# A selective-scan block with experts: scan tiles of 4 states x 32 rows, drives in SBUF, B and C through DRAM scratch

### Which function is being tuned?

```python
x = x + mixer(layernorm(x))      # x: 4 x 1024 tokens, 128 wide, f32; 8 heads of 16
x = x + experts(layernorm(x))    # 8 experts, 128 -> 256 -> 128, top 2 gated

# mixer, per head: 32 inner channels, 16 states
xin, z = split(einsum(x, W_in));  xc = silu(causal_conv4(xin) + conv_b)
dtr, B, C = split(einsum(xc, W_xp));  dt = softplus(dtr * W_dt + b_dt)
h_t = exp(dt_t * A) * h_{t-1} + dt_t * B_t * xc_t        # per channel and state
y_t = sum over states of h_t * C_t
out = einsum((y + Dp * xc) * silu(z), W_out)
# experts: softmax over the top 2 logits gates relu(x W1 + b1) W2 + b2
```

### What does the change do?

A tile becomes 4 states x 32 rows (8 heads x 4 channels) in place of one arrangement of 16 states x 8 heads, so the same fetched rows serve the four tiles of one set; the DRAM scratch holds one copy, and the fetch repeats each row four times. B and C are copied from PSUM to SBUF, written to scratch four times over and fetched as four tiles each. The decay gets buffers of its own, and the drive is written to SBUF. The PSUM banks set free go to stage A (two banks), hidden layers (two), expert outputs (two) and the router (one). The tables of slots are new.

```diff
-AHEAD = 8
-DRB = 3
+SETS = 6
+DEC = 6
+DRV = 3
...
-        cmat = sb("cmat", [P, 2, TOK])
-        rows = sb("rows", [P, 2, AHEAD, TOK])
-        spread = nc.dram_tensor("spread", [2, 2, NT, COPIES, P, TOK], F32, kind="Internal").ap()
+        rows = sb("rows", [P, 2, SETS, TOK])
+        decay = sb("decay", [P, DEC, TOK])
+        drive = sb("drive", [P, DRV, TOK])
+        bc_own = sb("bc_own", [P, 2, TOK])
+        bc = sb("bc", [P, 2, NQ, TOK])
+        spread = nc.dram_tensor("spread", [2, 2, NT, P, TOK], F32, kind="Internal").ap()
+        bc_all = nc.dram_tensor("bc_all", [2, 2, NQ * H, NS, NS, TOK], F32, kind="Internal").ap()
...
-        ps_dr = [... for i in range(DRB)]
-        ps_c = [... for i in range(2)]
+        ps_h = [... for i in range(2)]
+        ps_o = [... for i in range(2)]
+        ps_r = ctx.enter_context(nc.psum_tensor("ps_r", [P, TOK], F32))
...
+            def spread_bc(c, w, par):
+                sp.wait_ge(s_bc[w], c + 1)
+                nonneg(sp, s_pr if w else s_dr, DI * (c - 1))
+                for k in range(NS):
+                    sp.dma_start(bc_all[par, w, :, k, :, :], bc_own[:, w, :]).then_inc(s_bw[w], 16)
+            def fetch_set(c, T, R, par):
+                n = 2 * NS * c + NS * T + R
...
+                    source = spread[par, w, T, 32 * R:32 * R + 32, :].unsqueeze(1).to_broadcast([32, NS, TOK])
+                    sp.dma_start(rows[:, w, n % SETS, :], source).then_inc(s_ld[w][n % SETS], 16)
+            def fetch_bc(c, w, S, par):
...
+                source = bc_all[par, w, H * S:H * S + H, :, :, :].rearrange("h l m t -> (h l m) t")
+                sp.dma_start(bc[:, w, S, :], source).then_inc(s_bl[w][S], 16)
...
-                pool.tensor_tensor(prod[:, n_mod(i), :], state[:, n_mod(i), :], cmat[:, par, :],
+                pool.tensor_tensor(prod[:, n_mod(i), :], state[:, n_mod(i), :], bc[:, 1, S, :],
                                    ALU.mult).then_inc(s_pr, 1)
...
-                act.activation(rows[:, 0, i % AHEAD, :], rows[:, 0, i % AHEAD, :], ACT.Exp,
-                               scale=neg_a[:, d:d + 1]).then_inc(s_de, 1)
+                nonneg(act, s_h, n - DEC + 1)
+                act.activation(decay[:, n % DEC, :], rows[:, 0, place, :], ACT.Exp,
+                               scale=neg_a[:, i:i + 1]).then_inc(s_de, 1)
...
-                nonneg(dve, s_h, n - DRB + 1 + (i < 2))
-                dve.tensor_tensor(ps_dr[i % DRB][:, :], rows[:, 1, i % AHEAD, :], ps_ab[par][:, :],
+                nonneg(dve, s_h, n - DRV + 1)
+                dve.tensor_tensor(drive[:, n % DRV, :], rows[:, 1, place, :], bc[:, 0, S, :],
                                   ALU.mult).then_inc(s_dr, 1)
...
-                dve.tensor_tensor_scan(state[:, n_mod(i), :], rows[:, 0, i % AHEAD, :], ps_dr[i % DRB][:, :],
+                dve.tensor_tensor_scan(state[:, n_mod(i), :], decay[:, n % DEC, :], drive[:, n % DRV, :],
                                        initial, ALU.mult, ALU.add).then_inc(s_h, 1)
...
-                pe.matmul(hidden_bank(c, half)[:, :], w1[:, e, half * P:(half + 1) * P], xn2T[:, :],
+                pe.matmul(ps_h[half][:, :], w1[:, e, half * P:(half + 1) * P], xn2T[:, :],
```

More of the change, by code:

```diff
@@ L84 @@
[L84 to L94, removed]
+PE_AT = dict(turn=1, in0=4, in1=5, in2=5, in3=6, dtr=14, dt0=14, dt1=15, c=17, b=20, y=4, out=5, turn2=9,
+             route=13)
@@ new lines @@
+ACT_AT = dict(norm=0, xnT=1, cv0=4, cv1=8, silu=11, dtr=11, sp00=12, sp01=13, sp02=14, sp10=17, sp11=17,
+              sp12=18, c=18, b=21, norm2=10, turn2=11, expo=15)
+DVE_AT = dict(stat0=0, stat1=1, stat2=2, dt0=34, dt1=42, gate0=43, gate1=10, x2=15, cstat0=15, cstat1=16,
+              cstat2=16)
+POOL_AT = dict(rstd=0, mul0=17, mul1=20, rstd2=6)
+SP_AT = dict(xt=3, store=13, residual=10, spread00=14, spread10=17, spread01=26, spread11=20, bc0=25, bc1=16)
+SET0_AT = [20, 27, 31, 31]
+SET1_AT = [8, 9, 12, 12]
@@ new lines @@
+B_AT = [28, 33, 37, 40]
+C_AT = [30, 37, 43, 44]
+ROUTE_AT = [25, 26, 27, 28, 30, 31, 31, 32, 32, 33, 34, 35, 36, 36, 37, 38, 38]
+HIDDEN_AT = [13, 13, 17, 17, 17, 17, 18, 19, 22, 23, 23, 24, 28, 31, 31, 31]
+RELU_AT = [12, 12, 15, 15, 16, 18, 21, 23, 24, 26, 28, 30, 30, 30, 31, 31]
+EXPERT_AT = [16, 16, 17, 18, 19, 19, 23, 23, 28, 28, 31, 31, 32, 33, 33, 33]
+SCALE_AT = [19, 19, 23, 27, 30, 30, 35, 35]
+ADD_AT = [20, 25, 26, 28, 34, 34, 46, 47]
+HIDDEN_LAST = [12, 16, 16, 16, 17, 17, 18, 18, 18, 18, 18, 21, 28, 28, 30, 31]
@@ L96 @@
+RELU_LAST = [14, 14, 14, 14, 15, 15, 19, 19, 21, 23, 30, 32, 35, 38, 40, 40]
+EXPERT_LAST = [16, 17, 18, 18, 18, 18, 18, 18, 25, 25, 30, 31, 32, 39, 40, 40]
+SCALE_LAST = [19, 19, 20, 25, 32, 41, 44, 44]
+ADD_LAST = [18, 20, 21, 31, 31, 41, 48, 50]
 Y_AT = 6
 K_ID, K_YSEL = 0, 128
-K_HM1 = K_YSEL + NQ * 32
+K_HM1 = K_YSEL + 32
 K_HM2 = K_HM1 + H
@@ L204, in build @@
         acc = sb("acc", [P, TT, P])
-        ps_dr = [ctx.enter_context(nc.psum_tensor(f"ps_dr{i}", [P, TOK], F32)) for i in range(DRB)]
         ps_ab = [ctx.enter_context(nc.psum_tensor(f"ps_ab{i}", [P, TOK], F32)) for i in range(2)]
         ps_y = ctx.enter_context(nc.psum_tensor("ps_y", [P, TOK], F32))
-        ps_c = [ctx.enter_context(nc.psum_tensor(f"ps_c{i}", [P, TOK], F32)) for i in range(2)]
-        r_lg, r_eq, r_lg2 = (ps_c[1][:, TT * E * k:TT * E * (k + 1)].rearrange("p (t e) -> p t e", t=TT)
+        ps_h = [ctx.enter_context(nc.psum_tensor(f"ps_h{i}", [P, TOK], F32)) for i in range(2)]
+        ps_o = [ctx.enter_context(nc.psum_tensor(f"ps_o{i}", [P, TOK], F32)) for i in range(2)]
+        ps_r = ctx.enter_context(nc.psum_tensor("ps_r", [P, TOK], F32))
+        r_lg, r_eq, r_lg2 = (ps_r[:, TT * E * k:TT * E * (k + 1)].rearrange("p (t e) -> p t e", t=TT)
                              for k in range(3))
         ident = cst[:, K_ID:K_ID + P]
-        ysel = cst[:, K_YSEL:K_YSEL + NQ * 32].rearrange("p (q m) -> p q m", q=NQ)
+        ysel = cst[:, K_YSEL:K_YSEL + 32]
         head_of_in = cst[:, K_HM1:K_HM1 + H]
-        head_of_ch = cst[:, K_HM2:K_HM2 + H]
         head_of_x = cst[:, K_HMX:K_HMX + H]
-        turn = cst[:, K_TURN:K_TURN + P]
         order = cst[:, K_ORD:K_ORD + TT * E].rearrange("p (t e) -> p t e", t=TT)
@@ L241, in build @@
         s_xc = sem("xc_silu")
-        s_b = sem("b_ready")
-        s_c = sem("c_ready")
+        s_bc = [sem("b_ready"), sem("c_ready")]
+        s_bw = [sem("b_written"), sem("c_written")]
+        s_bl = [[sem(f"{name}_loaded_{S}") for S in range(NQ)] for name in ("b", "c")]
         s_spa = sem("softplus_act")
@@ L247, in build @@
         s_wr = [[sem(f"spread_{w}{T}") for T in range(NT)] for w in range(2)]
-        s_ld = [[sem(f"{name}_rows_{r}") for r in range(AHEAD)] for name in ("dt", "dx")]
+        s_ld = [[sem(f"{name}_rows_{r}") for r in range(SETS)] for name in ("dt", "dx")]
         s_de = sem("decay_ready")
@@ L349, in spread_out @@
                     nonneg(sp, s_h, DI * (c - 1))
[L350 to L369, removed]
+                sp.dma_start(spread[par, w, T, :, :], val[:, w, T, :]).then_inc(s_wr[w][T], 16)
+            def spread_bc(c, w, par):
[4 more added lines that the diff above has]
+            def fetch_set(c, T, R, par):
+                n = 2 * NS * c + NS * T + R
+                old = n - SETS
+                for w, used in ((0, s_de), (1, s_dr)):
+                    sp.wait_ge(s_wr[w][T], 16 * (c + 1))
+                    if old >= 0:
+                        sp.wait_ge(used, DI * (old // (2 * NS)) + DT * (old % (2 * NS) // NS) + DT - NS + old % NS + 1)
+                    source = spread[par, w, T, 32 * R:32 * R + 32, :].unsqueeze(1).to_broadcast([32, NS, TOK])
+                    sp.dma_start(rows[:, w, n % SETS, :], source).then_inc(s_ld[w][n % SETS], 16)
+            def fetch_bc(c, w, S, par):
+                sp.wait_ge(s_bw[w], 16 * NS * (c + 1))
+                if c > 0:
+                    sp.wait_ge(s_pr if w else s_dr, DI * (c - 1) + DT + NS * S + NS)
+                source = bc_all[par, w, H * S:H * S + H, :, :, :].rearrange("h l m t -> (h l m) t")
+                sp.dma_start(bc[:, w, S, :], source).then_inc(s_bl[w][S], 16)
             def opening():
@@ L376, in opening @@
                     spread_out(0, w, 0, 0)
-                for i in range(AHEAD):
-                    fetch(0, i, 0)
+                spread_bc(0, 0, 0)
+                fetch_set(0, 0, 0, 0)
+                fetch_bc(0, 0, 0, 0)
+                for R in range(1, NS):
+                    fetch_set(0, 0, R, 0)
+                fetch_bc(0, 0, 1, 0)
+                spread_bc(0, 1, 0)
+                for S in range(2):
+                    fetch_bc(0, 1, S, 0)
                 for w in range(2):
                     spread_out(0, w, 1, 0)
+                for S in range(2, NQ):
+                    for w in range(2):
+                        fetch_bc(0, w, S, 0)
             def step(ca, cb, cc, cd, par):
@@ L388, in step @@
```

(119 more changed lines are left out.)

150 lines of the change are left out of this document (59 added, 91 removed).

### What does the profiler show before the change?

How to read it: one execution, slowest core, us unless ns; L and a number is a source line. 1 busy time by engine, 2 the same in 40 slices (tenths; PEclk the granted TensorE clock), 3 DMA queues, 4 the chain that set the end, 5 groups by cost and what they waited for, 6 DMA issues and landing times. The chain is left out here.

```text
span 669.0 us, 8684 instructions
## 1 busy us (share of the span) xinstructions
PE 544.7 (81%) x2448; PEld 275.4 (41%) x2448; DVE 537.5 (80%) x890; ACT 435.6 (65%) x867; POOL 438.7 (66%) x402
## 2 busy tenths in 40 slices
PE   4708562789998989988999799898999895898696
PEld 1203110334552555444543455344635453355364
DVE  4248799999989978999999978998899889884300
ACT  2424842497679856796789566976788575483254
POOL 0025575477878778678867866877877777586133
PEclk9957675799999979999999999998999797899699
DMA  7399999988998899789988997889988997750000
GB/s 217 115 292 394 327 309 393 323 265 293 392 358 278 286 391 344 232 278 370 391 298 278 345 397 262 278 294 380 338 263 288 363 389 245 234 195 0 17 1 16
DMA packets 110134, 186.15 MB, mean 278 GB/s; under 512 B 9902, under 2 KB 23366, under 8 KB 110086
## 3 DMA queue, kind: packets, MB, share of 16 engines
q1 hardware_dynamic: 110086, 185.60, 80.5%
HBM read 141.52 MB, written 44.04 MB: 277 GB/s over the span
## 5 line engine op out<-in xcount | busy, mean ns | idle before, releaser
L422 POOL TENSOR_TENSOR prod<-state,cmat 128x512 f32<-128x512 f32 x256 | 320.4, 1272 | 114.1 <-DVE state L850 105.0
L490 ACT ACTIVATE rows<-rows,neg_a 128x512 f32<-128x512 f32 x256 | 176.2, 719 | 46.3 <-DMA rows<-spread 46.2
L831 DVE TENSOR_TENSOR ps_dr<-rows,ps_ab 128x512 f32<-128x512 f32 x256 | 173.0, 676 | 25.4 <-DMA rows<-spread 20.2
L850 DVE TENSOR_TENSOR_SCAN state<-rows,carry,ps_dr 128x512 f32<-128x512 f32 x128 | 162.5, 1270 | 7.7 <-ACT rows L490 6.7
L850 DVE TENSOR_TENSOR_SCAN state<-rows,ps_dr 128x512 f32<-128x512 f32 x128 | 154.9, 1210 | 17.1 <-ACT rows L490 16.9
L743 PE MATMUL ps_c<-xn2T,w 128*128 128x512 f32 x224 | 126.0, 645 | 9.1 <-ACT hid L528 9.1
L762 PEld LDWEIGHTS ps_c<-w,hid 128*128 128x128 f32 x896 | 115.2, 199 | 31.4 <-issue 29.7
L762 PE MATMUL ps_c<-w,hid 128*128 128x128 f32 x896 | 126.6, 289 | 0.0
L528 ACT ACTIVATE hid<-ps_c,b 128x512 f32<-128x512 f32 x112 | 77.2, 689 | 60.1 <-PE ps_c L743 59.6
L469 POOL TENSOR_TENSOR acc<-scaled,acc 128x512 f32<-128x512 f32 x56 | 71.2, 1271 | 32.1 <-ACT scaled L538 31.5
L656 PE MATMUL ps_y<-prod,cst 128*32 128x512 f32 x512 | 73.0, 641 | 18.2 <-POOL prod L422 18.2
(11 more groups left out here) (135 smaller groups left out, 525.9 us busy)
## 6 DMA issues: line engine op xcount, KB each, us to landing
rows<-spread SPq DMA_DIRECT2D x512, 256.0 KB, 6.2
spread<-val SPq DMA_DIRECT2D x32, 1280.0 KB, 9.7
xt<-x_in SPq DMA_DIRECT2D x8, 256.0 KB, 5.1
xres<-x_in SPq DMA_DIRECT2D x8, 256.0 KB, 5.8
block_out<-acc SPq DMA_DIRECT2D x8, 256.0 KB, 5.5
w<-w_in SPq DMA_DIRECT2D x1, 1024.0 KB
cw_b<-conv_w_in SPq DMA_DIRECT2D x1, 512.0 KB, 5.4
cst<-consts_in SPq DMA_DIRECT2D x1, 226.0 KB, 2.7
```

Source lines behind the costliest of these rows:

```text
L422: pool.tensor_tensor(prod[:, n_mod(i), :], state[:, n_mod(i), :], cmat[:, par, :], ALU.mult).then_inc(s_pr, 1)
L490: act.activation(rows[:, 0, i % AHEAD, :], rows[:, 0, i % AHEAD, :], ACT.Exp, scale=neg_a[:, d:d + 1]).then_inc(s_de, 1)
L831: dve.tensor_tensor(ps_dr[i % DRB][:, :], rows[:, 1, i % AHEAD, :], ps_ab[par][:, :], ALU.mult).then_inc(s_dr, 1)
L850: dve.tensor_tensor_scan(state[:, n_mod(i), :], rows[:, 0, i % AHEAD, :], ps_dr[i % DRB][:, :], initial, ALU.mult, ALU.add).then_inc(s_h, 1)
```

### How fast was the old version?

| | |
|---|---|
| time, median of 3 runs | 666.42 us (665.95 to 668.66) |
| profiled execution, its own time | 670.83 us |
| its span | 669.0 us |
| TensorE busy | 544.7 us (81%) |
| VectorE busy | 537.5 us (80%) |
| ScalarE busy | 435.6 us (65%) |
| GpSimd busy | 438.7 us (66%) |
| DMA | 186.15 MB, mean 278 GB/s, 80.5% of 16 engines' span |
| fetches of rows | 512 x 256 KB, 6.2 us to landing |

### Faster or slower?

Change in run time: +35.0%.

The kernel took 899.27 us (897.88 to 903.81) where it had taken 666.42: a ratio of 1.350, 95% interval 1.341 to 1.359. The profiled execution's span is 897.5 us, where it was 669.0. A kernel's executions can fall into a slower state of some per cent, as three of four do in the last experiment (617.43 to 618.99 us beside 608.13), and kernels are compared by their fast executions.

A forecast was written before the change was run, and what follows sets the result against it. VectorE was taken to set the pace, its drives and scans now taking turns with GpSimd's products: 8 chunks of about 102 us plus 111 us of opening and drain make 927 us. Predicted 925 us, range 643 to 985.

The forecast's parts named there:

- The cause: Per tile: drives and scans with both inputs in SBUF and GpSimd's 1.27 us products exclude each other, so they take turns.
- The step from a cast to two-input operations: VectorE beside GpSimd: a cast's collision (1.17 us beside a product, 0.22 alone) expected likewise for operations with two SBUF inputs.
- The tile: Scan loop: drive, scan and product in turn, 3.19 us less 0.2 to 0.3 overlap, so 92 to 102 us per chunk.
- VectorE's remaining 6 us: Per chunk: VectorE's work besides drives and scans, behind which 6 us of GpSimd's other work was to hide.
- 9 us of GpSimd's other work: Per chunk: GpSimd's work besides products is 15 us, of which 6 us were to hide behind VectorE's remaining work.
- Opening and drain: Start and end of the run, outside the 8 chunks: about 111 us, carried over unchanged into the sum.
- the sum of 927 us: Whole kernel: 8 chunks of about 102 us plus 111 us of opening and drain.
- The waits for rows and decays: Before drives and scans: fewer, smaller fetches give back waits of at most 20.2, 6.7 and 16.9 us.
- The other side: Whole kernel: SBUF reads do not exclude GpSimd, operations keep durations, near 643 us; chance of a faster kernel 0.28.
- the 25 us of waits: In the case without exclusion: some 25 of the 44 us of waits go, ending near 643 us.
- New tiling, scratch trips and new slots as the cause: Rival in the experiments: these, with the waits, cost the time, not the operands' place; no chance given.
- Two SBUF operands as slow in themselves: Rival in the drive-in-SBUF experiment: scans would be long even where GpSimd is idle; no chance given.

The follow-up runs named there:

- the last experiment: Kernel after the change, GpSimd's three large operations (product with C, sum of experts, dt*x) replaced by fills that write but do not read: 618.12 us, median of four.

### Why was the prediction right, and where its terms were off?

The prediction of 925 us (643 to 985) held 899.27.

**The cause.** It said that drives and scans, once both of their inputs lie in SBUF, and GpSimd's products, which read SBUF, shut each other out. That is the main cause of the loss. Moving only these two operands (B and the drive) to SBUF in the old kernel took it from 667.85 to 927.07 us. Putting a fill, which writes and does not read, in the place of each product in the new kernel brought it back to 669.76 us; the fills are also shorter (0.53 us against 1.27), but drives and scans with only a fill beside them lasted at most 0.69 and 1.28 us. The Trainium skill, "SBUF — State Buffer", section Who interferes with whom, says that a VectorE instruction with two SBUF inputs contends with a GpSimd one that reads SBUF and not with one that only writes it: the runs agree on both halves (scans of 2.28 us in the median beside products, 1.28 us beside a fill).

**The step from a cast to two-input operations.** The prediction took the collision over from a cast in the old trace (1.17 us beside a product, 0.22 alone) to another kind of operation. It held: scans went from 1.24 to 2.02 us on average. The cast's lines were read a little too simply: that product's own 1.62 us fit a wait for an earlier cast of 24x1024 elements, which ran from 107.77 to 108.43, and the product then held up the cast at 108.46. The old trace also had the collision elsewhere: of the operations with one tensor input of 4 columns that negate the mean, three took 1.25 to 1.32 us beside a product, against 0.16.

**The tile.** Drive, scan and product in turn were put at 3.19 us less 0.2 to 0.3 of overlap, so 92.5 to 95.7 us for 32 tiles, and a chunk at 102. From one scan start to the next the trace has 2.80 us most often (about 80 distances of 255 within 0.05 us), so the overlap is 0.39 us, and 28 distances are still the 1.7 to 1.8 us of before. Measured from the first to the last scan start, a chunk takes 100.5 us, 3.14 us per tile with everything in it. That the sum came so close is partly luck. Besides the tiles a chunk has VectorE's remaining 6 us and 9 us of GpSimd's other work that were not to hide behind them; the 102 us have room for only 6 to 10 of these 15. Added in full they give 107.5 to 111 us a chunk and 971 to 997 us in all. Tiles put too long and a term added short made up for each other.

**Opening and drain.** They were carried over at 111 us. After the change, the time outside the scans is 897.5 - 804 = 93.5 us; by the same reading it was 105 us before, so the term was 6 us too large from the start, and the change shortened it by 11.5: the first scan starts at 38.2 us (44.2 before) and 55 us follow the last start (61 before). With the 12 us of the chunks, 8 times 102 less 100.5, this is the whole distance of the sum of 927 us from the measured span.

**What the change gives.** The waits for rows and decays went as said, from 50.2 us of idle time before drives and scans to 12.7, but the collisions add 278.4 us to VectorE's busy time. With both operands moved in the old kernel the time was 927.07 us, and the whole change took 899.27, so all the rest is worth some 28 us there.

**The other side.** The case without exclusion was put at 643 us. With GpSimd's large reads replaced by fills, the new kernel took 618.12 us (608.13 to 618.99), and a chunk 64.9 us. So the 25 us of waits that this case let go look too few: VectorE's idle time there is 91 us in place of 131. Part of it is owed to the fills being 0.53 us where the products were 1.27, so 618 us is not what a kernel that does all the work would take; that was not measured.

**The rivals.** New tiling, scratch trips and new slots as the cause are out: 669.76 us with all of them in place and fills for products. Two SBUF operands as slow in themselves are out too: with fills for all of GpSimd's large operations, the drives and scans take 0.67 and 1.25 us. The write of the drive to SBUF is no part of it: with the drive alone moved and B left in PSUM, no drive lasted over 0.69 us, while its scans went to 1.65 us and the kernel to 819.4.

**TensorE.** Its busy time rose from 544.7 to 602.4 us for the same 2448 matmuls. It follows the loss and does not make it: it stands idle more, its weight loads wait 77 us for products before the sums over states, and its granted clock is 0.81 over the run where it was 0.91. Between 270 and 340 us it is busy for 54.9 of 70 us at 0.86, where it was busy for 64.3 at 1.00; from 60 to 130 us the clock is 0.66 before and after. With fills for GpSimd's large operations the same matmuls of the new kernel take 523.0 us at 0.93. It is not on the path of the scans: of the 12.7 us of idle time before drives and scans none ends with TensorE.

What stays open is the price of the scans' second operand in the new kernel alone. With the drives back in PSUM and the experts back on one bank each, it took 788.57 us, but VectorE waited for decays and products in stops of up to 10.5 us. These probably come from the order of work, in which the experts' old places in a step stood among new ones for everything else; that was not tested.

### What carries over to other kernels?

Where VectorE sets the pace and GpSimd works beside it on SBUF, the place of an operand is part of the schedule: one of the two inputs in PSUM kept them in parallel, and moving it to SBUF, with no operation added but one ScalarE copy per chunk for B, cost 68 us for the 256 drives, 152 for the 256 scans and 259 for both. Before PSUM is freed for something else, count how much of the time the other engine reads SBUF: a tile came out near the sum of both engines' work, 2.80 us where drive and scan alone take 1.77 and the product 1.27. If a profile shows VectorE at 91% and the instruction counts unchanged, compare the minimum of one group with its median and its mean. The scans' minimum is 1.21 us and their median 2.28; the drives' median is their free 0.67 us, and only the mean of 1.03 shows that 98 of them wait. Such a wait stands in no idle column.

### What did the runs show of the hardware that was not expected?

- The exclusion holds for the scan as for the plain multiply, although a scan takes 1.2 us for the same 512 columns that a drive takes in 0.67. A GpSimd copy of 4 columns waited 0.9 us for it (0.19 us before, 1.11 after), and the power operation on 4 columns, which took 1.02 us, takes 1.85 to 1.96 us with scans beside it.
- Two costs that each leave some work in parallel do not add up: 152 and 68 us alone, 259 together.
- Whichever starts second waits nearly to the end of the first, in both directions (a scan began 0.2 us before the product's record ended): products lasted 1.26 to 2.83 us, scans 1.21 to 2.30 us.
- GpSimd's fills of 128x512 took 0.52 us in the median and ran undisturbed beside two-input operations. The longest of the 256 took 0.99 us and started inside a cast on VectorE, which has one input, and the short cast behind it took 0.51 us where it takes 0.22: casts and that fill held each other up, multiplies or scans with two SBUF inputs and fills did not.
